# An eight-layer block on 8 cores: token tile 0 ordered ahead of tile 1 around the cross-attention

### Which function is being tuned?

```python
# L1 feed-forward: 8 experts of 128 -> 512 -> 128, two of them weighted in for each token
h = jax.nn.gelu(jnp.einsum('th,ehi->tei', xt, W1) + b1, approximate=False)
o = jnp.einsum('tei,eih->teh', h, W2) + b2
y = jnp.einsum('te,teh->th', gates, o)
...
# L2 cross-attention: 16 heads of 64, 256 tokens, 256 context tokens
q = (layernorm(latents) @ Wq).reshape(b, n, 16, 64); k, v = jnp.split(layernorm(context) @ Wkv, 2, axis=-1)
attn = jax.nn.softmax(jnp.clip(q @ k.T * 64 ** -0.5, -11.0, 11.0), axis=-1)
out = (attn @ v) @ Wo + bo
...
# L2 feed-forward: rows in blocks of 16, each block scaled by its largest, rounded to the fp4 grid
xq, wq = fp4_quant_dequant(x), fp4_quant_dequant(w)
h = jax.nn.silu(fp4_linear(x, w_gate)) * fp4_linear(x, w_up)
return fp4_linear(h, w_down)
...
# L3 cross-attention: one head
k = imagen @ Wk + bk; v = imagen @ Wv + bv
scores = (texto @ Wq + bq) @ k.T * 128 ** -0.5
x = x + jnp.tanh(g) * part(_layernorm(x))     # after every part
```

### What does the change do?

- Before the attention: the last two experts' outputs (e6, e7) are made and added by token tile (last_o, add_last_o), tile 0 first; the norm a2 is done by tile, tile 1 after tile 0; the queries are made in five pieces by tile (QUERY_TILES: first step, number of steps), the first two of one attention step each. The first attention steps need tile 0 alone.
- The values' product v(0) moves from before the f1 turn to the norm a2, and v(1) to v(3) move between it and the first attention step; their casts and low halves are steps of their own (v_high, v_low).
- In the attention: the scores go three steps ahead and the exponentials two steps ahead of the casts (before: two and one); the cast of step n stands ahead of the exponentials of step n+2; the turn of step n-2 stands ahead of the av of step n-1.
- Behind it: x of tile 0 is added at the last step, and its fp4 chain is spread between other VectorE work; tile 1's chain follows it. The keys and values of layer 3 (k3, v3) move there, too, and 6 fillers (3 and 3) replace 13.
- m3 and bias3 of layer 3 are single f32 matmuls in place of three f16 ones; the low halves of k3 and bq are gone.

```diff
+QUERY_TILES = [(0, 1), (1, 1), (2, 2), (4, 2), (6, 2)]
...
-    o += [("norm", "f1"), ("k_low", 0), ("k", 3), ("norm_end", "f1"), ("v", 0)] + turn("f1")
-    o += [("k_low", 1), ("k_low", 2), ("logits1", 0), ("route", "1"), ("f1_halves", 0), ("h", 0), ("h", 1), ("h", 2), ("k_low", 3), ("v_low", 0), ("w1_low", 2), ("w1_low", 3), ("piece_low", 5)]
+    o += [("norm", "f1"), ("k_low", 0), ("k", 3), ("norm_end", "f1")] + turn("f1")
+    o += [("k_low", 1), ("k_low", 2), ("logits1", 0), ("route", "1"), ("f1_halves", 0), ("h", 0), ("h", 1), ("h", 2), ("k_low", 3), ("w1_low", 2), ("w1_low", 3), ("piece_low", 5)]
 
 
     fill = [range(6 + 2 * e, min(8 + 2 * e, len(PIECES))) for e in range(E)]
-    early = (2, 2, 2, 2, 3, 3, 3, 0)
-    for e in range(E):
-        o += [("h", u) for u in (2 * e + 3, 2 * e + 4) if u < NU] + [("o", e)] + [("w1", e + 4)] * (e + 4 < E) + [("piece", i) for i in fill[e]] + weight_ops(early[e])
-        o += [("w1_low", e + 4)] * (e + 4 < E) + [("piece_low", i) for i in fill[e]] + ([("add_o", e - 1)] if e else []) + weight_ops(early[e] and 2)
-
-    o += [("exp_table", 0), ("v", 1), ("v", 2), ("v", 3), ("k3", 0), ("v3", 0), ("add_o", E - 1)]
-
-    o += [("norm", "a2"), ("v_low", 1), ("norm_end", "a2"), ("v_low", 2)] + turn("a2") + [("v_low", 3)] + [("k3_low", 0), ("bq", 0)]
-    o += [("q", 0), ("q", 1), ("s", 0), ("e", 0), ("q", 2), ("s", 1)]
+    early, late = (2, 2, 3, 3, 3, 3, 0, 0), (2, 2, 2, 2, 3, 3, 0, 0)
+    ahead = [[u for u in (2 * e + 3, 2 * e + 4) if u < NU] for e in range(E)]
+    ahead[E - 3], ahead[E - 2] = ahead[E - 3] + ahead[E - 2], []
+    for e in range(E - 2):
+        o += [("h", u) for u in ahead[e]] + [("o", e)] + [("w1", e + 4)] * (e + 4 < E) + [("piece", i) for i in fill[e]] + weight_ops(early[e])
+        o += [("w1_low", e + 4)] * (e + 4 < E) + [("piece_low", i) for i in fill[e]] + ([("add_o", e - 1)] if e else []) + weight_ops(late[e])
+    o += [("exp_table", 0), ("last_o", (E - 2, 0)), ("add_o", E - 3), ("last_o", (E - 1, 0)), ("add_last_o", (E - 2, 0)), ("last_o", (E - 2, 1)), ("add_last_o", (E - 1, 0))]
+    o += [("stats", ("a2", 0)), ("norm", ("a2", 0)), ("last_o", (E - 1, 1)), ("add_last_o", (E - 2, 1)), ("v", 0), ("norm_end", ("a2", 0)), ("turn", ("a2", 0)), ("v", 1)]
+    o += [("add_last_o", (E - 1, 1)), ("stats", ("a2", 1)), ("norm", ("a2", 1)), ("v_high", 0), ("v_low", 0), ("q", 0), ("norm_end", ("a2", 1))]
+    o += [("v_high", 1), ("v_low", 1), ("q", 1), ("s", 0), ("e", 0), ("s", 1), ("e", 1), ("turn", ("a2", 1)), ("q", 2), ("v", 2), ("v_high", 2), ("v_low", 2), ("s", 2)]
     for n in range(NI + 3):
-        o += [("s", n + 2)] * (n + 2 < NI) + [("e", n + 1)] * (n + 1 < NI) + [("p", n)] * (n < NI) + [("q", n + 3)] * (n + 3 < NC)
-        o += [("turn_w", 0)] * (n == NI)
-        o += [("av", n - 1), ("heads", n - 1)] * (0 <= n - 1 < NI) + [("turn_w", 1)] * (n == NI)
-        o += [("turn_o", n - 2)] * (0 <= n - 2 < NI) + [("proj", n - 3)] * (0 <= n - 3 < NI)
-        o += [("add_proj", 0), ("stats", ("f2", 0)), ("quant_x", (0, 0, 1))] * (n == NI)
-
-    o += [("turn_w", 2), ("add_proj", 1), ("stats", ("f2", 1)), ("quant_x", (1, 0, 1))]
-    o += [("quant_x", (j, i, i + 1)) for i in (1, 2) for j in range(TT)] + [("norm", ("f2", j)) for j in range(TT)]
-    o += [("quant_x", (j, i, i + 1)) for i in range(3, QX_OPS - 2) for j in range(TT)] + [("quant_x", (j, QX_OPS - 2, QX_OPS)) for j in range(TT)]
-    o += both("abs_x") + turn("f2") + [("gateup2", 0), ("quant_h", (0, 0, 1)), ("gateup2", 1), ("quant_h", (1, 0, 1)), ("m3", 0), ("bias3", 0)]
+        o += [("s", n + 3)] * (n + 3 < NI) + [("p", n)] * (n < NI) + [("e", n + 2)] * (n + 2 < NI)
+        o += [("v", 3), ("v_high", 3), ("v_low", 3)] * (n == 0) + [("q", n + 3)] * (n in (0, 1)) + [("turn_w", 0)] * (n == NI)
+        o += [("turn_o", n - 2)] * (0 <= n - 2 < NI) + [("av", n - 1), ("heads", n - 1)] * (0 <= n - 1 < NI)
+        o += [("turn_w", 1)] * (n == NI) + [("proj", n - 3)] * (0 <= n - 3 < NI)
+        o += [("add_proj", 0), ("stats", ("f2", 0)), ("quant_x", (0, 0, 1))] * (n == NI - 1)
+        o += ([("quant_x", (0, 1, 2)), ("turn_w_low", 0)] + [("quant_x", (0, i, i + 1)) for i in range(2, QX_SCALED)] + [("turn_w_low", 1)]) * (n == NI)
+
+    o += [("abs_x", 0), ("turn_w", 2), ("k3", 0), ("v3", 0), ("bq", 0), ("add_proj", 1), ("quant_x", (0, 6, 7)), ("stats", ("f2", 1)), ("quant_x", (0, 7, 8)), ("quant_x", (1, 0, 1)), ("quant_x", (0, 8, 9))]
+    o += [("quant_x", (1, 1, 2)), ("norm", ("f2", 0)), ("quant_x", (1, 2, 3)), ("quant_x", (1, 3, 4)), ("quant_x", (1, 4, 5)), ("turn", ("f2", 0)), ("quant_x", (1, 5, 6))]
+    o += [("norm", ("f2", 1)), ("abs_x", 1)] + [("quant_x", (1, i, i + 1)) for i in range(6, QX_OPS)] + [("gateup2", 0), ("turn", ("f2", 1)), ("quant_h", (0, 0, 1))]
+    o += [("gateup2", 1), ("quant_h", (1, 0, 1)), ("m3", 0), ("bias3", 0)]
     o += [("quant_h", (j, i, i + 1)) for i in range(1, QH_OPS - 2) for j in range(TT)] + [("quant_h", (j, QH_OPS - 2, QH_OPS)) for j in range(TT)]
...
+    if step == "last_o":
+        e, j = k
+        return [(("last_o", k), ("last_added", TT * j + e - (E - 2) + 1))]
...
-    return {"q": lambda: 4 + k % 2, "av": lambda: 4 if k < NI - 1 else 0, "turn_o": lambda: 5, "proj": lambda: 6 + k, "turn_w": lambda: 1 + k}.get(name, lambda: None)()
+    return {"v": lambda: (6, 7, 6, 6)[k], "q": lambda: (4, 5, 7, 7, 7)[k], "av": lambda: 4 if k < NI - 1 else 0, "turn_o": lambda: 5, "proj": lambda: 6 + k, "turn_w": lambda: 1 + k}.get(name, lambda: None)()
...
-FILLERS = {("turn", ("f2", 0)): [(13, None, 0)], ("turn_h", 0): [(7, "u2_used", TT), (7, "fp4_scaled", TT + 1)], ("turn", ("a3", 0)): [(4, None, 0)],
+FILLERS = {("turn", ("f2", 0)): [(3, None, 0)], ("turn", ("f2", 1)): [(3, None, 0)], ("turn_h", 0): [(7, "u2_used", TT), (7, "fp4_scaled", TT + 1)], ("turn", ("a3", 0)): [(4, None, 0)],
             ("turn_p3", 0): [(4, None, 0)], ("turn", ("f3", 0)): [(5, None, 0)], ("logits3", 0): [(2, None, 0)], ("turn_f3", (0, 0)): [(2, None, 0)],
...
+                    if n[0] == "a2":
+                        j = slice(n[1], n[1] + 1)
+                        g.tensor_tensor(RSTD[:, j], VAR[:, j], MHALF[:, 0:1], ALU.pow).then_inc(EV["rstd_ready"], 1)
+                        continue
...
-                if step == "v":
+                if step == "v_high":
...
-                    high(("k3", 0), K3H[:, :], "k3_high", n=T, bias=vec("bk"))
+                    high(("k3", 0), K3F[:, :], "k3_ready", n=T, bias=vec("bk"))
                 if step == "bq":
 
-                    a.activation(BQH[:, :], IDENT[:, :], ACT.Identity, scale=0.0, bias=vec("bq")).then_inc(EV["bq_high"], 1)
+                    a.activation(BQF[:, :], IDENT[:, :], ACT.Identity, scale=0.0, bias=vec("bq")).then_inc(EV["bq_ready"], 1)
...
+                if step == "add_last_o":
+
+                    e, j = k
+                    n = TT * j + e - (E - 2)
+                    if n == 0:
+                        dve.wait_ge(EV["expert_added"], E - 2)
+                    elif n % TT:
+                        dve.wait_ge(EV["last_added"], n)
+                    b = until_filled(dve, "last_o", k)
+                    V.scalar_tensor_tensor(col(X, j), b[:, 0:D], G[:, j, e:e + 1], col(X, j), ALU.mult, ALU.add).then_inc(EV["last_added"], 1)
                 if step == "q":
-                    low(("q", k), Q2L[:, k, :], Q2H[:, k, :], "q_low", "q_high", k + 1, n=2 * T, scale=SCALE2)
+                    first, n = QUERY_TILES[k]
+                    c = slice(first * T, (first + n) * T)
+                    low(("q", k), Q2L[:, c], Q2H[:, c], "q_low", "q_high", k + 1, n=n * T, scale=SCALE2)
...
-                if step == "turn_w" and k < 2:
+                if step == "turn_w_low":
                     w = ("L2g", "L2u")[k]
                     low(("turn_w", k), wl(w), wh(w), "turned_w_low", "turned_w_high", k + 1, n=K2 * P)
...
-                if step == "k3_low":
-                    low(("k3", 0), K3L[:, :], K3H[:, :], "k3_low", "k3_high", 1, n=T, add=vec("bk"))
-                if step == "bq":
-                    dve.wait_ge(EV["bq_high"], 1)
-                    V.tensor_scalar(BQL[:, :], BQH[:, :], vec("bq"), -1.0, ALU.subtract, ALU.mult).then_inc(EV["bq_low"], 1)
...
+                if step == "last_o":
+                    e, j = k
+                    pe.wait_ge(experts_loaded[e], 16)
+                    pe.wait_ge(EV["gelu"], (e + 1) * M1 // HU)
+                    b = until_free("last_o", k)[:, 0:D]
+                    for m in range(M1):
+                        u, h = (e * M1 + m) // HU % NH, m % HU * T + j * P
+                        mm(b, HF[:, u, h:h + P], w2(e, m), start=m == 0, stop=False)
+                    fill(add_bias(b, "b2", rows=SEL[:, e * P:(e + 1) * P]), "last_o", k)
                 if step == "q":
+                    first, n = QUERY_TILES[k]
+                    half = first // NC
                     if k == 0:
```

(49 more changed lines are left out.)

### What did one profiled run look like?

How to read it: one execution, slowest core, us unless ns; L and a number is a source line. 1 busy time by engine, 2 the same in 40 slices (tenths; PEclk the granted TensorE clock), 3 DMA queues, 4 the chain that set the end, 5 groups by cost and what they waited for, 6 DMA issues and landing times.

```text
span 137.1 us, 2752 instructions; the slowest of 8 cores (135.4 to 137.1 us)
## 1 busy us (share of the span) xinstructions
PE 102.4 (75%) x977; PEld 76.5 (56%) x977; DVE 104.9 (76%) x338; ACT 75.5 (55%) x174; POOL 12.0 (9%) x37
## 2 busy tenths in 40 slices
PE   0155833598989999999687667957878568788993
PEld 0133522375779999996455556947725226354472
DVE  4658698888697769984847898797896996767971
ACT  3369482326699864463667969775324222334630
POOL 5232003022000000000100000000040000403000
PEclk9999999999999999999999999999999999999999
DMA  6899999993000000000000000000000000000001
GB/s 102 200 277 288 324 330 334 354 337 128 0 0 0 0 5 0 0 0 7 0 0 0 5 0 5 0 0 5 0 0 2 0 5 2 0 0 0 0 5 38
DMA packets 3281, 9.44 MB, mean 69 GB/s; under 512 B 500, under 2 KB 1268, under 8 KB 3268
## 3 DMA queue, kind: packets, MB, share of 16 engines
q1 hardware_dynamic: 3268, 9.26, 22.1%
HBM read 9.13 MB, written 0.13 MB: 68 GB/s over the span
## 4 chain that ended last, share of the span: by engine, by line
PE 40%; DVE 35%; ACT 12%; issue 7%; DMA 2%; POOL 1%; SPq 0%; DVEq 0%; ACTq 0%
PE bank L1339 11%; PE bank L1189 5%; PE bank L1203 5%; PE bank L1191 4%; PE bank L1190 4%; DVE experts L1076 4%; ACT experts L670 3%; DMA ctx_turned<-ctx_turned_dram 2%; PE bank L1349 2%; ACT experts L677 2%; DVE stats L758 2%; POOL rstd L545 1%; DVE experts L1082 1%; PE bank L1365 1%; DVE weights_lo L903 1%
## 5 line engine op out<-in xcount | busy, mean ns | idle before, releaser
L1339 PE MATMUL bank<-experts,hidden 128*128 128x128 f32 x128 | 16.4, 279 | 0.0
L650 ACT ACTIVATE hidden<-bank,vectors 128x256 f32<-128x256 f32 x32 | 12.5, 482 | 6.3 <-PE bank L1191 6.2
L1339 PEld LDWEIGHTS bank<-experts,hidden 128*128 128x128 f32 x128 | 15.6, 192 | 0.2
L1203 PE MATMUL bank<-identity,normed 128*128 128x128 f32 x14 | 4.1, 351 | 12.5 <-DVE normed L893 10.3
L1213 PE MATMUL bank<-zeros 128*128 128x512 f16 x49 | 12.2, 379 | 1.8 <-DVE fp_hidden L1115 1.6
L1203 PEld LDWEIGHTS bank<-identity,normed 128*128 128x128 f32 x14 | 2.1, 151 | 15.2 <-issue 5.8
L1076 DVE TENSOR_TENSOR experts<-experts 128x1024 f16<-128x1024 f32 (+1 forms) x9 | 9.9, 1104 | 0.9 <-ACT experts L677 0.9
L1378 PE MATMUL bank<-values_one_hi,experts 128*128 128x65 f16 x64 | 6.6, 194 | 4.3 <-DVE experts L1082 4.3
L670 ACT ACTIVATE experts<-bank 128x512 f32<-128x512 f32 x16 | 8.7, 600 | 1.0 <-PE bank L1365 1.0
L543 POOL TENSOR_TENSOR tail_rstd<-tail_var_eps,minus_half 128x2 f32<-128x2 f32 x6 | 4.1, 698 | 55.7 <-DVE tail_var_eps L859 55.7
L1365 PE MATMUL bank<-hidden,keysT_hi 64*128 64x128 f16 x128 | 6.8, 217 | 2.7 <-DVE hidden L746 2.1
(11 more groups left out here) (290 smaller groups left out, 311.8 us busy)
## 6 DMA issues: line engine op xcount, KB each, us to landing
experts<-experts_dram SPq DMA_DIRECT2D x8, 512.0 KB, 12.4
weights_stage<-weights_dram SPq DMA_DIRECT2D x3, 512.0 KB, 7.4
weights_stage<-weights_dram SPq DMA_DIRECT2D x1, 832.0 KB, 19.1
weights_stage<-weights_dram SPq DMA_DIRECT2D x1, 640.0 KB, 18.0
fp_weight_rows<-fp_rows_dram SPq DMA_DIRECT2D x1, 576.0 KB, 16.4
weights_stage<-weights_dram SPq DMA_DIRECT2D x1, 424.0 KB, 4.5
weights_stage<-weights_dram SPq DMA_DIRECT2D x1, 196.0 KB, 17.0
bias_rows<-bias_rows_dram SPq DMA_DIRECT2D x1, 131.2 KB
```

Of the source, the lines that this page charges most:

```text
L650: z = a.activation(HF[:, k % NH, i * T:(i + 1) * T], b[:, i * T:(i + 1) * T], ACT.Gelu, bias=VEC[:, m:m + 1], scale=1.0)
L1203: i = nc.tensor.transpose(b[0:rows, n * P:(n + 1) * P], src, IDENT[:, :])
L1339: mm(col(b, j), HF[:, u, h:h + P], w2(k, m), start=m == 0, stop=False)
```

### What were the times without the change?

| | |
|---|---|
| time, median of 3 runs | 139.03 us (138.71 to 139.40) |
| profiled execution's own time | 138.91 us |
| its span, slowest core (all cores) | 137.1 us (135.4 to 137.1) |
| granted TensorE clock, mean of a core | 0.998 to 1.000 |
| TensorE matmul busy | 102.4 us (75%) |
| VectorE busy | 104.9 us (76%) |
| ScalarE busy | 75.5 us (55%) |
| GpSimd busy | 12.0 us (9%) |
| chain that ended last, by engine | PE 40%, DVE 35%, ACT 12%, issue 7%, DMA 2%, POOL 1% |

### Faster or slower?

The kernel now needs 3.8% less time.

| | before | changed |
|---|---|---|
| time, median of 4 runs on one chip | 139.20 us | 133.77 us (133.41 to 133.90) |
| ratio to before, 95% interval | | 0.9615 (0.9585 to 0.9644) |
| profiled execution's own time, its span | 138.91, 137.1 us | 133.41, 131.6 us |
| spans of the 8 cores | 135.4 to 137.1 us | 130.5 to 131.6 us |
| busy: TensorE, VectorE, ScalarE | 102.4, 104.9, 75.5 us | 100.1, 104.6, 75.4 us |

A forecast was written before the change was run, and what follows sets the result against it. No engine is always full; VectorE is the attention's floor, so gains come from filled gaps. Four terms, 0.5, 2.0, 1.5 and 1.2 us, sum to 5.2: 139.0 - 5.2 = 133.8 us, range 131.4 to 136.9.

The forecast's parts named there:

- The exponentials two steps ahead: Third term, attention: of VectorE's 3.2 us idle, exponentials two steps ahead should take back about half, 1.5 us.
- Tile 0's lead, 3.4 us less what the values' work takes on VectorE: Second term, last expert's output to first exponentials: 3.4 us from earlier x and smaller query piece, counted as 2.0 us.
- v(0) leaves the chain: First term, ahead of layer 1's experts: v(0)'s 0.60 us evacuation leaves, is redone later in gaps; gain 0.5 us.
- The rounding by tile and the gate and up: Fourth term, behind the attention: 4.5 us from adding tile 1's x to last rounding shortens; with gate and up, 1.2 us.
- VectorE is the floor in the attention: Attention: VectorE, busy 18.83 of 22.00 us, is nearest its limit, so gains must come from filled gaps.
- The f32 products of layer 3 are off the path: Layer 3: its f32 products are off the path; no term of the sum is given to them.
- The strongest rival: Gate and up: 6 fillers drop clock to 1.2 GHz, adding 4.28 us; gains mostly lost, 140.6 us; slower given 0.06.

### Why the time fell by 5.4 us, and where the prediction was right and wrong

The prediction was 139.0 - 5.2 = 133.8 us, the time 133.77 us. That the sum met it this closely is luck: of its four terms one named the wrong cause, another was half its size and a third left out the clock, while the turn's place, which stood in no term, gave 1.2 to 1.4 us in place of the 1.5 us of the wrong one.

**The main cause.** Tile 0's lead through the last experts, norm and queries is the largest part. With both tiles taken through the norm, the turn and the queries as a pair again, all else as changed, the kernel took 136.19 us (ratio to before 0.9801 against 0.9615): 2.6 us, give or take 0.6. About 1.9 us of it is the order itself, by the cores with an undisturbed clock (132.9 against 131.0 us of span); the rest goes with TensorE's clock, which in that run fell on five of the eight cores from the 2.4 toward the 1.2 GHz level (granted 0.50 from 68 to 72 us on one of them) after the pair's norm had kept TensorE waiting. Besides it: the turn's place in the attention loop 1.2 to 1.4 us, the values' product v(0), moved out of the chain ahead of layer 1's experts, 1.0 us, the fp4 rounding of x by tile 1.0 us. These add up to 5.8 or 6.0 us against 5.4 measured, which is within their intervals of 0.3 to 0.7 us each.

**"The exponentials two steps ahead take back half of VectorE's 3.2 us of idle time, 1.5 us": wrong.** Put back to one step ahead in the changed kernel, they cost nothing, give or take 0.6 us (133.29 us, ratio 0.9608, against 0.9615). The idle time was real, and about as much of it was taken back as forecast, but by another line of the change that the prediction passed over: the turn (transposition) of step n-2 now stands ahead of the product with the values of step n-1 in TensorE's queue. Before, ready exponentials waited up to 1.27 us behind the evacuation of a turn that itself waited, in TensorE's queue, behind a product that waited for VectorE. Moving that turn alone in the kernel before gave 137.15 against 138.74 us (ratio 0.9899), and the distance from step to step went from 2.76 to 2.39 us. Two steps of lead bring 0.09 us a step more (2.30), 0.34 us over the four steps measured, and lose it again at the loop's start: the third low half of the attention comes at 77.94 us, with one step of lead at 77.47, of which 0.16 us is a first load that landed sooner in that trace. That leaves 0.3 us, and in the step order more scores and exponentials stand ahead of the first casts there. The step that failed was reading "VectorE waited for an exponential" as "the exponential should be issued earlier", without asking what ScalarE was waiting for at that moment.

**"Tile 0's lead, 3.4 us less what the values' work takes on VectorE: 2.0 us": right, but without the clock.** From the last expert's output to the first exponentials it took 8.0 us before and 65.74 - 61.76 = 4.0 us after. The third low half of the attention followed the last expert's output only 1.2 us sooner (16.18 us behind it, 17.35 before), as the values' casts and low halves now stand in between, as the prediction said; what the lead is worth with that work in place is told by the run with the pair: about 1.9 us on the cores whose clock stayed, 2.6 us in the time. The prediction counted no clock in this term, and looked for the danger of a falling clock at the fillers (matmuls on zeros) behind the attention instead, where it stayed at the 2.4 GHz level (4.45 us of TensorE work in 6.00 us at a granted clock of 1.00). The Trainium skill, TensorE: Matmul & The Clock Gate, section "What's actually happening", says that the throttled clock is the default and that activity releases it; the falls behind a wait of TensorE agree, but not every core with that wait fell.

**"v(0) leaves the chain, 0.60 us of evacuation, 0.5 us net": right, but half its size.** Moving v(0) alone in the kernel before gave 1.0 us (ratio 0.9931, 0.9911 to 0.9951). From the norm to the experts' first output it took 5.69 us for 7.16. The matmuls of v(0) stood ahead of the turn on TensorE, as its cast stood ahead of the turn's evacuation (the copy out of PSUM) on ScalarE, and both were on the chain: the evacuation started 0.33 us behind the norm for 1.21. Most of the rest lies in the experts' first 16 matmuls, which paused for a low half on VectorE before and took 4.23 us from start to end (35.04 to 39.27 us); without v(0) they run in one piece (3.56 us).

**"The rounding by tile and the gate and up, 1.2 us": right.** Interleaved again, with the 13 fillers, the kernel lost 1.0 us, give or take 0.6 (ratio 0.9688 against 0.9615). In the two traces the chain of dependent small operations shrank by 0.4 us only (4.5 to 4.1 us). The larger part, 0.95 us, lies behind it: tile 0's first gate operation on VectorE starts at once behind tile 1's last rounding, where it came 1.8 us later before.

**"VectorE is the floor in the attention": right.** In the even part of the changed kernel's loop it is busy 12.01 of 12.30 us. In the 8 us ahead of it, it is not the limit (6.47 us).

**"The f32 products of layer 3 are off the path": not tested by itself, but the traces agree.** From the last rounding of the hidden numbers to the end it took 23.28 us before and 23.31 after.

The strongest rival, a clock that falls with fewer fillers in the gate and up stage and a loop that gives back its gain, did not come about: the granted clock there was 1.00 on all eight cores, and from the last expert output to the last low half of the attention the changed kernel took 28.56 us for 31.40. The clock did fall in one run, but elsewhere, where tile 0's lead was taken away.

### What carries over to other kernels?

In a loop over several engines, ask of each idle stretch not only which result was late but what stood ahead in the waiting engine's queue: here a turn placed behind a product that waits cost 0.37 us a step, and moving one line gave 1.4 us. A chain from one stage to the next can be shortened by splitting the work so that the first part of the next stage needs only the first part of this one; here that was the largest gain, and with it the granted clock stayed at 1.00 through that passage. Undo each part of a change alone before crediting it: a total that meets the forecast says nothing of its terms.

### What did the runs show of the hardware that had not been expected?

The granted clock can differ between cores that run the same program at the same point. With both tiles taken through the norm as a pair, five of eight cores fell below 2.4 GHz between 64 and 72 us, one of them to a granted 0.50 for 4 us, and three did not. From 60 to 64 us, all at a granted 1.00, TensorE was busy for nearly the same time on one that fell and on one that did not (2.75 and 2.80 us), and another that fell was busy for 3.38 us. Those five ended 0.8 us or more behind the other three. The other two executions behind that kernel's time show such lower means of the clock (0.987 and 0.936), too, on six and on four cores; those behind the other kernels' times show none but 1.00 and 0.95 (0.947 to 0.950). What decides between the cores these runs do not tell.

A lower mean clock does not always cost time. In the changed kernel's profile core 0 has a mean of 0.948, since it was granted 0.65 from 16 to 24 us and 0.50 from 24 to 32 us, while the weights were still being loaded (mean busy share of the DMA engines 0.99 or more). Its span is 130.9 us, no longer than the others' (130.5 to 131.6).
